# Last graph layer of a four-layer network: the aggregation's output with nodes on partitions, the bias as an extra row of the product

### What is the reference?

```python
def layer_norm(x, gamma, beta):
    mu = jnp.mean(x, axis=-1, keepdims=True)
    var = jnp.mean(jnp.square(x - mu), axis=-1, keepdims=True)
    return (x - mu) * jax.lax.rsqrt(var + 1e-05) * gamma + beta

def _L3_gnn_ref(x, adj, W_rel, b_rel, W_root, ln_gamma, ln_beta):
    h = layer_norm(x, ln_gamma, ln_beta)
    agg = jnp.einsum('bij,bjh->bih', adj, h)
    conv = jnp.einsum('bkh,ho->bko', agg, W_rel) + b_rel + jnp.einsum('bkh,ho->bko', h, W_root)
    return x + jax.nn.relu(conv)

# reference(): after layers L0, L1 and L2 have updated x
h = jnp.maximum(_layernorm(x, axis=-1), 0.0)
x = x + _L3_gnn_ref(h, adj, ...)
```

### Which lines change?

The product is turned round: a chunk of the transposed adjacency is the weights and `hw` is what moves, so that the sum comes out with nodes on partitions, as `xh` and the output are. The bias is a 126th row of `hw`'s last chunk, and the adjacency tiles have a row of ones below their last chunk; five small transfers set these rows once. The maximum with zero moves into VectorE's last operation. `hT` becomes two tiles, and the aggregation waits for `out_ready` of two graphs before. In the list of inputs `b_rel_row` (1 x 128) and `ones_row` (1 x 500) stand in place of `b_rel`.

```diff
@@
-        adjT = [sb(f"adjT{a}", [P, 2, C, N]) for a in range(LANES)]
+        adjT = [sb(f"adjT{a}", [P + 1, 2, C, N]) for a in range(LANES)]
...
@@ -1036,10 +1035,14 @@
         back_done, x3_ready = sem("back_done"), sem("x3_ready")
 
         adj3 = [adjT[a][:, i] for i in range(2) for a in range(LANES)]
+        edge_set = sem("edge_set")
+
+
+        hw = sb("hw", [P + 1, C, D])
         adj3_loaded = [sem(f"adj3_loaded{i}") for i in range(4)]
 
         def load_adj3(sp, i, b):
-            sp.dma_start(adj3[i], adjT_rows[:, ds(b, 1)].rearrange("p b c n -> p (b c) n"))\
+            sp.dma_start(adj3[i][0:P], adjT_rows[:, ds(b, 1)].rearrange("p b c n -> p (b c) n"))\
                 .then_inc(adj3_loaded[i], 16)
 
         def rows(q):
@@ -1061,6 +1064,9 @@
                 sp.wait_ge(pen_ready, C * B)
                 for i in range(4):
                     load_adj3(sp, i, i)
+                for i in range(4):
+                    sp.dma_start(adj3[i][P:P + 1, C - 1, :], t["ones_row"]).then_inc(edge_set, 16)
+                sp.dma_start(hw[P:P + 1, C - 1, :], t["b_rel_row"]).then_inc(edge_set, 16)
 
             @block.tensor
             def _(pe):
@@ -1242,9 +1248,7 @@
         h1 = [sb(f"h1_{i}", [P, C, D]) for i in range(2)]
         xh = [sb(f"xh_{i}", [P, C, D]) for i in range(SLOTS)]
         hn = sb("hn", [P, C, D])
-        hT = sb("hT", [D, N])
-        hw = sb("hw", [P, C, D])
-        cT = sb("cT", [D, N])
+        hT = [sb(f"hT3_{i}", [D, N]) for i in range(2)]
         ob = [sb(f"ob_{i}", [P, C, D]) for i in range(2)]
 
         st3_ready, mv3_ready, var3_ready, rstd3_ready = (sem("st3_ready"), sem("mv3_ready"),
@@ -1253,14 +1257,11 @@
         sth_ready, mvh_ready, varh_ready, rstdh_ready = (sem("sth_ready"), sem("mvh_ready"),
                                                          sem("varh_ready"), sem("rstdh_ready"))
         hn_ready, hnT_done, hT_ready = sem("hn_ready"), sem("hnT_done"), sem("hT_ready")
-        hw_done, hw_ready, conv_done, cT_ready = (sem("hw_done"), sem("hw_ready"),
-                                                  sem("conv_done"), sem("cT_ready"))
-        cback_done, out_ready = sem("cback_done"), sem("out_ready")
+        hw_done, hw_ready, conv_done = sem("hw_done"), sem("hw_ready"), sem("conv_done")
+        out_ready = sem("out_ready")
         out_stored = [sem(f"out_stored{i}") for i in range(2)]
         out_rows = out.rearrange("b (c p) d -> p b c d", p=P)
-        conv_out = [L[:, 0, 0:N], L[:, 1, 0:N]]
-        back_out = [Y[0:P, 0, :].rearrange("p (c d) -> p c d", c=C),
-                    Y[0:P, 1, :].rearrange("p (c d) -> p c d", c=C)]
+        conv_out = [L[0:P, i, :].rearrange("p (c d) -> p c d", c=C) for i in range(2)]
 
         def turns(eng, body):
 
@@ -1342,62 +1343,60 @@
                         ins = nc.tensor.transpose(M[:, chunk(c)], hn[:, c, :], ident[0:P, 0:P])
                     ins.then_inc(hnT_done, 1)
 
-                def back(m, i):
-                    pe.wait_ge(cT_ready, m + 1)
-                    for c in range(C):
-                        ins = nc.tensor.transpose(back_out[i % 2][:, c, :], cT[:, chunk(c)],
-                                                  ident[:])
-                    ins.then_inc(cback_done, 1)
+                def conv(m, i):
+
+                    for ic in range(C):
+                        mm(conv_out[i % 2][:, ic, :], hT[i % 2][:, chunk(ic)], w_root[:],
+                           start=True, stop=False)
+                        for jc in range(C):
+                            rows = P + 1 if jc == C - 1 else P
+                            ins = mm(conv_out[i % 2][:, ic, :], adj3[i][0:rows, jc, chunk(ic)],
+                                     hw[0:rows, jc, :], start=False, stop=(jc == C - 1))
+                    ins.then_inc(conv_done, 1)
 
                 def body(u, first, last):
                     for i in range(SLOTS):
                         m = SLOTS * u + i
                         pe.wait_ge(hT_ready, m + 1)
                         for c in range(C):
-                            ins = mm(Z[0:P, c, :], hT[:, chunk(c)], w_rel[:], start=True,
+                            ins = mm(Z[0:P, c, :], hT[i % 2][:, chunk(c)], w_rel[:], start=True,
                                      stop=True)
                         ins.then_inc(hw_done, 1)
-                        mm(conv_out[i % 2], w_root[:], hT[:], start=True, stop=False)
-
                         if not (last and i == SLOTS - 1):
                             norm_transpose(m + 1)
-                        if not (first and i == 0):
-                            back(m - 1, i - 1)
                         pe.wait_ge(hw_ready, m + 1)
                         pe.wait_ge(adj3_loaded[i], 16 * u + 16)
-                        for c in range(C):
-                            ins = mm(conv_out[i % 2], hw[:, c, :], adj3[i][:, c, :], start=False,
-                                     stop=(c == C - 1))
-                        ins.then_inc(conv_done, 1)
-
+                        if not (first and i < 2):
+                            pe.wait_ge(out_ready, m - 1)
+                        conv(m, i)
+
+                pe.wait_ge(edge_set, 16 * 5)
                 norm_transpose(0)
                 turns(pe, body)
-                pe.wait_ge(out_ready, B - 2)
-                back(B - 1, SLOTS - 1)
 
             @block.scalar
             def _(act):
                 fn = nc.scalar.activation
 
-                def scale_shift(m):
+                def scale_shift(m, i, first):
 
                     act.wait_ge(hnT_done, m + 1)
-                    fn(hT[:], M[:, 0:N], ACT.Identity, bias=beta[:], scale=gamma[:])\
+                    if not first:
+                        act.wait_ge(conv_done, m - 1)
+                    fn(hT[i % 2][:], M[:, 0:N], ACT.Identity, bias=beta[:], scale=gamma[:])\
                         .then_inc(hT_ready, 1)
 
                 def body(u, first, last):
                     for i in range(SLOTS):
                         m = SLOTS * u + i
                         act.wait_ge(hw_done, m + 1)
-                        fn(hw[:], Z[0:P, :, :], ACT.Copy).then_inc(hw_ready, 1)
+                        if not (first and i == 0):
+                            act.wait_ge(conv_done, m)
+                        fn(hw[0:P, :, :], Z[0:P, :, :], ACT.Copy).then_inc(hw_ready, 1)
                         if not (last and i == SLOTS - 1):
-                            scale_shift(m + 1)
-                        act.wait_ge(conv_done, m + 1)
-                        if not (first and i == 0):
-                            act.wait_ge(cback_done, m)
-                        fn(cT[:], conv_out[i % 2], ACT.Relu, bias=b_rel[:]).then_inc(cT_ready, 1)
-
-                scale_shift(0)
+                            scale_shift(m + 1, i + 1, first and i == 0)
+
+                scale_shift(0, 0, True)
                 turns(act, body)
 
             @block.vector
@@ -1455,12 +1454,13 @@
 
                 def finish(m, i, u, free):
 
-                    dve.wait_ge(cback_done, m + 1)
+                    dve.wait_ge(conv_done, m + 1)
                     dve.wait_ge(xh_ready, m + 1)
                     if not free:
 
                         dve.wait_ge(out_stored[i % 2], 16 * (SLOTS // 2 * u + i // 2))
-                    tt(ob[i % 2][:], back_out[i % 2], xh[i % SLOTS][:], ALU.add)\
+                    nc.vector.scalar_tensor_tensor(ob[i % 2][:], conv_out[i % 2], 0.0,
+                                                   xh[i % SLOTS][:], ALU.max, ALU.add)\
                         .then_inc(out_ready, 1)
 
                 def body(u, first, last):
```

More of the change, by code:

```diff
@@ L78, in build @@
         w_root = sb("w_root", [D, D])
-        b_rel = sb("b_rel", [D, 1])
         gamma = sb("gamma", [D, 1])
@@ L216, in build @@
             (node_mask[:], t["node_mask"]), (adj25[:], t["adj25"]), (w_rel[:], t["w_rel"]),
-            (w_root[:], t["w_root"]), (b_rel[:], t["b_rel"]), (gamma[:], t["gamma"]),
+            (w_root[:], t["w_root"]), (gamma[:], t["gamma"]),
             (beta[:], t["beta"]),
@@ L281, in load_adjT @@
                 def load_adjT(a, p):
-                    sp.dma_start(adjT[a][:, ds(p % 2, 1)].rearrange("p o c n -> p (o c) n"),
+                    sp.dma_start(adjT[a][0:P, ds(p % 2, 1)].rearrange("p o c n -> p (o c) n"),
                                  adjT_rows[:, ds(p * LANES + a, 1)]
@@ L329, in set_diagonal @@
                 def set_diagonal(a, p):
-                    blocks = [adjT[a][:, ds(p % 2, 1), c, chunk(c)].rearrange("p o n -> p (o n)")
+                    blocks = [adjT[a][0:P, ds(p % 2, 1), c, chunk(c)].rearrange("p o n -> p (o n)")
                               for c in range(C)]
@@ L786, in mask @@
                     tt(S[:, c, :], S[:, c, :],
-                       adjT[a][:, ds(p % 2, 1), c, :].rearrange("p o n -> p (o n)"), ALU.mult)\
```

(4 more changed lines are left out.)

### What does the profiler show before the change?

How to read it: one execution, slowest core, us unless ns; L and a number is a source line. 1 busy time by engine, 2 the same in 40 slices (tenths; PEclk the granted TensorE clock), 3 DMA queues, 4 the chain that set the end, 5 groups by cost and what they waited for, 6 DMA issues and landing times. The chain is left out here.

```text
span 1617.7 us, 25915 instructions
## 1 busy us (share of the span) xinstructions
PE 1480.4 (92%) x8166; PEld 1017.7 (63%) x8166; DVE 1099.0 (68%) x3100; ACT 697.8 (43%) x1149; POOL 272.0 (17%) x528
## 2 busy tenths in 40 slices
PE   5999899999999999999999999999999996585766
PEld 3666566766766667666666676666666664573433
DVE  3556567767676677667776767667766767648852
ACT  2333345534563365445544555346445552211221
POOL 2002010211031012111121103101310112104431
PEclk9999999999999999999999999999999998697988
DMA  5300100110011001100010002000100010021333
GB/s 156 118 0 8 43 1 0 62 50 0 0 56 56 0 0 40 69 3 0 25 66 21 0 9 78 25 0 0 49 0 1 0 50 1 14 86 49 122 122 106
DMA packets 44263, 60.13 MB, mean 37 GB/s; under 512 B 2567, under 2 KB 43588, under 8 KB 44228
## 3 DMA queue, kind: packets, MB, share of 16 engines
q1 hardware_dynamic: 44228, 59.69, 10.7%
HBM read 55.60 MB, written 4.10 MB: 37 GB/s over the span
## 5 line engine op out<-in xcount | busy, mean ns | idle before, releaser
L786 DVE TENSOR_TENSOR S<-S,adjT 125x500 f32<-125x500 f32 x448 | 293.3, 681 | 228.5 <-ACT S L665 216.8
L476 PE MATMUL L<-qT,xT 128*125 128x500 f32 x896 | 433.5, 583 | 0.0
L486 PE MATMUL Y<-zaug,S 125*125 125x129 f32 x3584 | 421.3, 275 | 6.8 <-DVE S L786 6.6
L486 PEld LDWEIGHTS Y<-zaug,S 125*125 125x125 f32 x3584 | 408.3, 188 | 13.3 <-DVE S L786 7.2
L665 ACT ACTIVATE S<-L 125x500 f32<-125x500 f32 x448 | 249.7, 585 | 61.9 <-PE L L476 61.9
L670 ACT ACTIVATE tT<-M,b_now 128x500 f32<-128x500 f32 x112 | 75.8, 677 | 416.4 <-PE M L496 416.4
L476 PEld LDWEIGHTS L<-qT,xT 128*125 128x125 f32 x896 | 146.0, 188 | 77.4 <-issue 61.0
L362 POOL COPY w_now<-w1T 128x128 f32 (+1 forms) x56 | 36.7, 655 | 932.3 <-ACT uT L674 932.0
L796 DVE SCALAR_TENSOR_TENSOR ysum<-zaug,Y 125x258 f32<-125x258 f32 x224 | 94.4, 421 | 91.7 <-PE Y L486 90.0
L469 PEld LDWEIGHTS Z<-w0T,xT 128*125 128x125 f32 x896 | 117.2, 190 | 52.7 <-issue 52.7
L504 PE MATMUL M<-tT,w_now 128*128 128x500 f32 x224 | 121.7, 625 | 5.7
(11 more groups left out here) (134 smaller groups left out, 1566.2 us busy)
## 6 DMA issues: line engine op xcount, KB each, us to landing
adjT<-in_adjT SPq DMA_DIRECT2D x32, 976.6 KB
adjN<-in_adj SPq DMA_DIRECT2D x16, 976.6 KB
X<-in_x SPq DMA_DIRECT2D x8, 500.0 KB
out_x<-ob SPq DMA_DIRECT2D x16, 250.0 KB
w1g<-in_w1g SPq DMA_DIRECT2D x1, 640.0 KB
w2g<-in_w2g SPq DMA_DIRECT2D x1, 640.0 KB
wqT<-in_wqT SPq DMA_DIRECT2D x1, 448.0 KB, 4.2
w0T<-in_w0T SPq DMA_DIRECT2D x1, 448.0 KB, 5.0
```

The lines of the kernel that those rows point to most:

```text
L476: mm(LOGIT[c], xT[a][:, chunk(c)], qT[:], start=True, stop=True)\
L486: ins = mm(y_out(ic), S[:, jc, chunk(ic)], zaug[a][:, jc, :], start=(jc == 0), stop=(jc == C - 1))
L786: tt(S[:, c, :], S[:, c, :], adjT[a][:, ds(p % 2, 1), c, :].rearrange("p o n -> p (o n)"), ALU.mult)\
```

### How long did it take before?

| quantity | value |
|---|---|
| time, median of 3 runs | 1619.93 us (1617.55, 1620.23, 1619.93) |
| span of the profiled execution | 1617.7 us; the nearest of the three times is 1617.55 us, none is listed for it alone |
| busy: TensorE, VectorE, ScalarE, GpSimd | 1480.4, 1099.0, 697.8, 272.0 us |
| 1470 to 1490 us: TensorE, VectorE busy; transfers | 15.71 of 20 us, 16.49 of 20 us; 59 GB/s |
| 1490 to 1510 us: the same | 16.49, 17.35; 124 GB/s |
| 1550 to 1570 us: the same | 14.22, 11.39; 122 GB/s |
| 1600 to 1618 us: the same | 10.95, 2.08 of 18 us; 90 GB/s |

### What was expected?

The prediction took the last layer's transfers to set the pace. It added 0.6 us at the end and half of the start's 1 us, about 1 us more than 1619.93, and gave 1620.8 us, range 1617.5 to 1624.0.

### What happened to the run time?

Run time stayed within half a per cent, up by 0.35%.

The changed kernel takes 1623.9 us (median of 5 runs, 1623.63 to 1627.29), beside 1619.75 us for the kernel before in the same session: so the medians are 4.15 us apart. The ratio over all runs is 1.0035, 95% interval 1.0022 to 1.0047, which on 1620 us would be 5.7 us: the change is slower by 4 to 6 us. The profiled execution has a span of 1622.2 us (its own time is 1624.13 us), against 1617.7 us before.

A forecast was written before the change was run, and what follows sets the result against it.

The forecast's parts named there:

- Both places that it named as lying on the path: Last layer: root product behind the wait at the start, up to 1 us; last aggregation's wait at the end, 0.6 us.
- transfers set the pace: Last layer, second half: SyncE issues a 6.77 us load and a 3.01 us store, about 10 us per graph.
- the engines' savings: Last layer, per graph: TensorE wins about 0.4 us, ScalarE a 0.68 us pass, VectorE nothing; none on the path.
- 40 narrow records take 4.7 us: Last layer's products per graph: estimated from an earlier layer's aggregation of the same shape, 0.118 us per record.
- the first adjacency load may start up to 1 us later: Start of last layer: root product stands behind the wait for the next graph's transpose; half of 1 us was summed.
- 4.7 us of products: Last aggregation: starts after the output wait at 1608.12, ends at 1612.8; last output at about 1613.0 instead of 1612.41.
- strongest way to a slower kernel: Last graph: narrow products at the lower clock take twice 4.7 us; with the late start about 1626 us; slower 17%.

### Why was the prediction wrong?

The prediction gave 1620.8 us, 1 us more than before, and held a change within 0.2% for likeliest (74%). The time was 1623.9 us, a ratio of 1.0035 (1.0022 to 1.0047). That is inside the stated range by 0.1 us only, and the loss is four times the forecast or more. Both places that it named as lying on the path were the right ones, and both were sized too small.

**Main cause.** TensorE's product of the first graph with `w_root` (the root product) stands behind its wait for the second graph's normalisation, where before the change it filled that wait. This delays the end of the first aggregation, and with it the first adjacency load that is issued in this layer and the stream of transfers that sets the pace. With the first graph's root products alone put back ahead of the wait, the changed kernel takes 0.9996 (0.9982 to 1.0009) of the time before; with the root product alone moved behind the wait, the old kernel takes 1.0026 (1.0014 to 1.0037). A second, smaller place is the last aggregation, which waits for the output of two graphs before. It is read from profiles: with four PSUM banks, which take this wait away, the last output came 5.59 us after the third-last one, in place of 7.16. The times do not show it clear of noise: 1.0017 (1.0004 to 1.0031) with four banks alone. With both mended it is 0.9990 (0.9978 to 1.0003), and nothing of the loss is left.

**That transfers set the pace, and that the engines' savings are off the path: right.** Loads and stores are issued back to back in the second half of the layer, 6.73 and 2.98 us after, 6.77 and 3.01 us before. ScalarE lost its pass per graph and the time did not fall.

**That 40 narrow records take 4.7 us: right at the full clock.** With four PSUM banks the last aggregation took 4.66 us at a granted clock of 1.00. Narrow products were not the loss, since the kernel with both places mended has them too.

**Step that failed: "the first adjacency load may start up to 1 us later", of which half went into the sum.** The 1 us was the root product's 1.00 us at the full clock, from the end of the layer. At the start of the layer the granted clock was 0.50 (1.2 GHz): in the kernel before, the same wide product took 1.87 us there. In the change TensorE waited 3.29 us for the second graph's normalisation, and the clock then was 0.50 from 1472.8 to 1477.3 us, up to 12.7 us after the layer's first transpose; in the kernel before it was 1.00 from 10.3 us on. The stretch up to the end of the first aggregation went from 4.49 to 6.86 us, and the load came 2.27 us later. That is one pair of executions. The four-bank kernel, whose start is that of the change, has its first load at 14.56 us after the first transpose, and the old kernel with only the last wait added, whose start is the old one, at 13.11; so the delay was 1.45 to 2.27 us. In the old kernel the moved root product delayed the load by 0.99 us. Taking half of the size had no reason either: the product had been filling a wait, and now none of it does.

**What the later load is worth.** That the loss comes through the loads can be followed in the profiles of the seven kernels whose first load goes out right behind the first aggregation. In all of them SyncE issues the second store 28.5 to 28.6 us after the first transpose, so the engines' outputs are not late. In the three with the root product behind the wait the second load takes 1.88 to 2.06 us to issue, and the ninth goes out after 90.3 to 93.2 us; in the four with it ahead, 0.67 to 0.72 us, and 88.0 to 88.8 us. How large the loss gets does not follow from the load's delay. Put back, the root products brought the load 1.93 us earlier and the end of the layer 4.15 us; the moved root product in the old kernel delayed the load by 0.99 us and the end by 5.5 us, with a ratio that stands for about 4 us; and with the load held back by one more graph, 5.73 us, the end came only 2.98 us later. From the first load to the end of the last load's issue it took 112.6 to 117.7 us for the same bytes, and 115.5 against 114.3 us even where the start was untouched, so a part of this varies between executions. Why it does stays open.

**Step that failed: "4.7 us of products", the last aggregation at the full clock.** It waited 2.04 us for the output tile, the granted clock was 0.56 over its first 3.9 us, and it took 6.3 us. The outputs of graphs 13 and 15, the last, stood 7.16 us apart instead of 4.98: 2.2 us, where the prediction had 0.6. In the old kernel the same wait alone was 1.66 us, the clock stayed at 1.00 and the distance grew by 1.0 us. The prediction named this mechanism, the lower clock together with a late start, as its strongest way to a slower kernel, but priced it at 1626 us, with the whole aggregation at the lower clock.

### What carries over to other kernels?

A product that fills a wait ahead of the first transfer of a stream is worth keeping there, even where TensorE is otherwise off the path: price its move at the clock that the profile shows in that stretch, not in the steady part. Look at the first and the last turn of a pipeline by themselves, since a wait that a neighbour implies in every other turn may stand alone in the last; a third and fourth buffer took it away here at no cost that the times show. Compare profiles from an event inside the stage: the layer began between 1463.18 and 1465.66 us in the executions here, which would have hidden half of these shifts.

### What did the runs show of the hardware?

- The granted clock can fall when a wait is already over and the engine busy again. In the change it was 1.00 over the last aggregation's wait of 2.04 us and 0.94 in the 0.4 us after it, then 0.51 from 1610.9 to 1614.1 us. With the first root products put back the wait there was 3.41 us: the clock was 1.00 during it and 0.50 in the next 3.4 us. After a wait of 1.66 us in the old kernel and of 0.69 us with four banks it stayed at 1.00. These are four kernels, and no run changed the wait alone, so that its length decides is not shown. The aggregation took 6.3 us after 2.04 us of waiting and 4.66 us with four banks.
- The transfers of this layer hold a share of 0.33 to 0.34 of the 16 transfer engines and 119 to 124 GB/s, in stretches of 20 us from 1485 to 1585 us. That is 5.3 of 16 engines. The Trainium skill says in "DMA: Bandwidth & Descriptors", section "Why a DMA increments its semaphore by 16 and not by 1", that a transfer uses the largest number of engines up to 16 that divides the slowest dimension on both of its sides; for 125 partitions that is 5. The trace has 5.3, near it and not the same: five engines without a pause would be a share of 0.31. The share is a mean over all 16 and shows no engine by itself, and no run here tried another number of partitions.
- The time that SyncE spends on one issue grows where loads and stores stand back to back: a load took 0.29 us to issue when no transfer was under way (1479.69 us), and one of the same size 6.73 us later in the layer (1556.01 us).
